# A two-layer graph kernel (GAT, then gated multi-head attention): how the small vectors are spread, where 1/std is applied, fillers on TensorE, one maximum transpose per graph, and a split last gate

## The edit

Six things change.

1. The vector a is loaded as one row of 2 KB, second in the list of loads, and a matmul with a row of ones spreads it over the partitions into a bank; VectorE reads it there.
2. In the first layer norm VectorE now writes max(x - mean, 0) without 1/std, and no longer waits for ScalarE there. 1/std is applied by ScalarE as it copies the product out (`scale=rstd`), since a positive factor of a row commutes with the ReLU and with the product. The copy of the transposed features needs no ReLU any more.
3. Matmuls whose result nobody reads (`keep_warm`, 512 columns each) stood 9 at the start. There are now 4, 2, 4 and, ahead of the third graph's sibling rows, 9 more.
4. The maxima of all 8 heads of a graph go into one pair of transposes and one copy: their parts lie in 4 of the 32 rows of each head's place, and the matmul that adds them picks its two rows by a selection matrix `sel` in place of ones. This leaves 4 pairs in place of 8; `scores_t` of the first 4 heads now waits for the maxima of all 8.
5. For the last graph the gate goes by tile: two banks, each tile's exponential, logarithm, product, sum and store by themselves, and the matmuls of the first half of the features issued ahead of the second half's.
6. The order of the calls on every engine, the banks, and what VectorE, ScalarE and GpSimd each take are laid out anew.

```diff
+        selc, sel = sb("selc", [P, FT], f32), sb("sel", [P, FT, P], f32r)
...
-        w0s, a0s = sb("w0s", [P, FT, F + 2], f32), sb("a0s", [P, 2, F], f32)
+        w0s, a0r = sb("w0s", [P, FT, F + 2], f32), sb("a0r", [1, 2 * F], f32)
...
-        NMW = sbs("NMW", FT, [P, T, P], f32)
-        NMT = sbs("NMT", FT, [P, N], f32r)
+        NMW, NMT = sbs("NMW", 2, [P, T, P], f32), sbs("NMT", 2, [P, N], f32r)
...
             def keep_warm(n, k):
+
+                if k in freed:
+                    pe.wait_ge(*freed[k])
                 for _ in range(n):
                     pe.matmul(banks[k][:, :], identb[:, :], identb[:, :].rearrange("p (a c) -> p a c", a=1).broadcast_to([P, 4, P]),
                               start=True, stop=True)
...
+            def vector_rows(k):
+
+                pe.wait_ge(a0_in, 16)
+                ps = take(k, "a0", wa_made, 1)
+                pe.matmul(ps[:, :], oner[0:1, :].bitcast(f32), a0r[:, :], start=True, stop=True).then_inc(a0_mm, 1)
...
-            def max_transposes(o, g, k):
-                pe.wait_ge(m_lo, FT * g + o + 1)
-                ps = take(k, ("m", o, g), m_out, FT * g + o + 1)
-                for t in range(T):
-                    last = pe.transpose(ps[:, t * P:(t + 1) * P], NMW[o][:, t, :], ident[:, :])
+            def max_transposes(g, k):
+                pe.wait_ge(m_lo, g + 1)
+                ps = take(k, ("m", g), m_out, g + 1)
+                for t in range(T):
+                    last = pe.transpose(ps[:, t * P:(t + 1) * P], NMW[g % 2][:, t, :], ident[:, :])
...
-                    pe.matmul(ps[r][:, :], oner[d, :], NMT[o][d, :].rearrange("p (a n) -> p a n", a=1).broadcast_to([DK, T, N]),
+                    pe.matmul(ps[r][:, :], sel[d, o, :], NMT[g % 2][d, :].rearrange("p (a n) -> p a n", a=1).broadcast_to([DK, T, N]),
...
-            def gate_x(g, k):
+            def gate_x(g, *ks):
+
                 if g == 0:
                     pe.wait_ge(w_lo[3], 1)
                     pe.wait_ge(bg_lo, 1)
                 pe.wait_ge(h_lo, g + 1)
-                ps = take(k, ("z", g), z_exp, g + 1)
-                pe.matmul(ps[:, :], oner[:, :], bgw[:, :].rearrange("p (a n) -> p a n", a=1).broadcast_to([P, T, F]), start=True, stop=False)
-                for t in range(T):
-                    s = slice(t * P, (t + 1) * P)
-                    split_products(ps[:, t * F:(t + 1) * F],
-                                   [(H2h[g][:, f, s], H2l[g][:, f, s], wgh[:, f, :], wgl[:, f, :]) for f in range(FT)],
-                                   start=False, stop=False)
-
-            def gate_c(g):
-                pe.wait_ge(c_out, FT * (g + 1))
-                if g == 0:
-                    pe.wait_ge(w_in[4], 16)
-                for t in range(T):
-                    for f in range(FT):
-                        last = pe.matmul(ring["z", g][:, t * F:(t + 1) * F], C[g % 2][:, f, t * P:(t + 1) * P], wgc[:, f, :],
-                                         start=False, stop=(t == T - 1 and f == FT - 1))
-                last.then_inc(z_mm, 1)
+                n = T // len(ks)
+                for i, k in enumerate(ks):
+                    ps = take(k, ("z", g, i), z_exp, upto(g, n * i + n - 1))
+                    pe.matmul(ps[:, 0:n * F], oner[:, :], bgw[:, :].rearrange("p (a n) -> p a n", a=1).broadcast_to([P, n, F]), start=True, stop=False)
+                    for t in range(n * i, n * i + n):
+                        s = slice(t * P, (t + 1) * P)
+                        ring["zt", g, t] = ps[:, (t % n) * F:(t % n + 1) * F]
+                        split_products(ring["zt", g, t], [(H2h[g][:, f, s], H2l[g][:, f, s], wgh[:, f, :], wgl[:, f, :]) for f in range(FT)],
+                                       start=False, stop=False)
+                ring["zn", g] = n
+
+            def gate_c(g, f=None):
+
+                for half in range(FT) if f is None else (f,):
+                    pe.wait_ge(c_out, FT * g + half + 1)
+                    if g == 0 and half == 0:
+                        pe.wait_ge(w_in[4], 16)
+                    for t in range(T):
+                        last = pe.matmul(ring["zt", g, t], C[g % 2][:, half, t * P:(t + 1) * P], wgc[:, half, :],
+                                         start=False, stop=(half == FT - 1 and (t + 1) % ring["zn", g] == 0))
+                        if half == FT - 1:
+                            last.then_inc(z_mm, 1)
...
-            keep_warm(9, 7); feature_transposes(0, 0); products(0, 0, 1); products(1, 0, 2); sibling_rows(0, 3)
-            feature_transposes(1, 4); products(0, 1, 5); products(1, 1, 6); graph_sum(0, 7); sibling_rows(1, 0)
-            feature_transposes(2, 1); products(0, 2, 2); bias_rows(3); products(1, 2, 4); feature_transposes(3, 5)
-            sibling_rows(2, 6); feature_transposes2(0, 7); products(0, 3, 0); graph_sum(1, 1); qk_product(0, 0, 2)
...
-            weighted(0, 3, 3, added=4); gate_c(2); c_transposes(2, 4); weighted(1, 3, 0, added=4); gate_x(3, 2)
-            c_transposes(3, 1); gate_c(3)
...
+            keep_warm(4, 0); vector_rows(0); keep_warm(2, 1); feature_transposes(0, 1); keep_warm(4, 2)
+            products(0, 0, 2); products(1, 0, 3); feature_transposes(1, 4); sibling_rows(0, 5); products(0, 1, 6)
+            feature_transposes(2, 7); products(1, 1, 1); products(0, 2, 0); products(1, 2, 2); sibling_rows(1, 3)
+            graph_sum(0, 4); feature_transposes(3, 5); keep_warm(9, 6); sibling_rows(2, 6); bias_rows(7)
+            graph_sum(1, 1); feature_transposes2(0, 3); products(0, 3, 4); products(1, 3, 0); qk_product(0, 0, 2)
+            qk_product(1, 0, 6); sibling_rows(3, 5); feature_transposes2(1, 1); values(0, 3)
...
+            scores_t(0, 3, 6, 4, 1, 5); weighted(1, 2, 7, added=4); scores_t(1, 3, 2, 3, 6, 4); gate_c(2)
+            weighted(0, 3, 1, added=4); c_transposes(2, 7); weighted(1, 3, 5, added=4); gate_x(3, 2, 3)
+            c_transposes(3, 6); gate_c(3, 0); gate_c(3, 1)
...
+            def selections():
+
+                dve.wait_ge(c_made, 7)
+                for o in range(FT):
+                    dve.reduce_sum(selc[:, o:o + 1], ident[:, :].rearrange("p (r d) -> p r d", d=DK)[:, :, o:o + FT + 1:FT],
+                                   axis=mybir.AxisListType.XY).then_inc(sel_made, 1)
+                dve.wait_ge(sel_made, FT)
+                for o in range(FT):
+                    dve.tensor_copy(sel[:, o, :], selc[:, o:o + 1].broadcast_to([P, P])).then_inc(sel_made, 1)
+
...
-                dve.wait_ge(a0_in, 16)
+                dve.wait_ge(a0_mm, 1)
                 for j in range(2):
                     for f in range(FT):
-                        last = dve.tensor_tensor_reduce(out=C[j][:, f, :], in0=w0s[:, f, 0:F], in1=a0s[:, j, :], scale=1.0, scalar=0.0,
+                        last = dve.tensor_tensor_reduce(out=C[j][:, f, :], in0=w0s[:, f, 0:F], in1=ring["a0"][:, j * F:(j + 1) * F], scale=1.0, scalar=0.0,
...
+            def features_out(g):
+                dve.wait_ge(h_t, g + 1)
+                if g >= 2:
+                    dve.wait_ge(wh_mm, T * (g - 1))
+                dve.tensor_copy(flat(HT[g % 2][:, :, :]), ring["h", g][:, :]).then_inc(h_out[g], 1)
...
             def normalise(k, g):
-                dve.wait_ge(ln_rstd[k], g + 1)
-                if k == 0 and g >= 2:
-                    dve.wait_ge(h_t, g - 1)
-                to = (XN1[g % 2], XN2[g])[k]
-                for t in range(T):
-                    last = dve.tensor_scalar(to[:, t, :], X[g][:, t, :], mv[:, k, g, t, 0:1], rstd[:, k, g, t:t + 1], ALU.subtract, ALU.mult)
+
+                if k == 0:
+                    dve.wait_ge(ln_mv[0], g + 1)
+                    if g >= 2:
+                        dve.wait_ge(h_t, g - 1)
+                    for t in range(T):
+                        last = dve.tensor_scalar(XN1[g % 2][:, t, :], X[g][:, t, :], mv[:, 0, g, t, 0:1], 0.0, ALU.subtract, ALU.max)
+                else:
+                    dve.wait_ge(ln_rstd[1], g + 1)
+                    for t in range(T):
+                        last = dve.tensor_scalar(XN2[g][:, t, :], X[g][:, t, :], mv[:, 1, g, t, 0:1], rstd[:, 1, g, t:t + 1], ALU.subtract, ALU.mult)
...
-            def max_parts(o, g):
-
-                dve.wait_ge(s_max, NH * g + HG * (o + 1))
-                if g == 0 and o == 0:
+            def max_parts(g):
+
+                dve.wait_ge(s_max, NH * (g + 1))
+                if g < 2:
                     dve.wait_ge(z_made, 3)
-                if g:
-                    dve.wait_ge(m_t, FT * (g - 1) + o + 1)
-                part = NMW[o][:, :, :].rearrange("p t (r d) -> p t r d", d=DK)
-                dve.tensor_copy(part[:, :, :, 0].bitcast(f32r), NM[g % 2][:, o, :, :]).then_inc(m_hi, 1)
-                dve.wait_ge(m_hi, FT * g + o + 1)
-                dve.tensor_tensor(part[:, :, :, 1], NM[g % 2][:, o, :, :], part[:, :, :, 0], ALU.subtract).then_inc(m_lo, 1)
+                else:
```

(95 more changed lines are left out.)

153 lines of the change are left out of this document (64 added, 89 removed).

## The computation

```python
h = relu(layernorm(x))
# layer 0, GAT
Wh = h @ W
e = leaky((Wh @ a1)[:, :, None] + (Wh @ a2)[:, None, :])
e = where(adj > 0, e, -9e15)
x = x + leaky(softmax(e, axis=1) @ Wh)
# layer 1, 8 heads of 32 features
h = relu(layernorm(x))
q, k, v = h @ Wq.T, h @ Wk.T, h @ Wv.T
attn = softmax(where(adj != 0, q @ k.T / sqrt(32), -inf), axis=-1)
c = attn @ v
gate = sigmoid(concat([c, h]) @ Wg.T + bg)
x = x + gate * h + (1 - gate) * c
```

## Where the time went without the edit

| what | value |
|---|---|
| time, median of 3 (lowest to highest) | 122.87 us (122.54 to 122.9) |
| the profiled execution's own time | 122.76 us |
| its span, slowest core (all cores) | 120.6 us (118.7 to 120.6) |
| PE busy | 104.2 us, 86% |
| DVE, ACT, POOL busy | 78.5, 63.3, 41.3 us |
| chain that ended last, by engine | PE 79%, DVE 5%, DMA 5%, ACT 5% |
| mean granted TensorE clock, core 6 | 0.936 of full speed |
| loads and stores | 6.03 MB |

### Its profile

How to read it: one execution, slowest core, us unless ns; L and a number is a source line. 1 busy time by engine, 2 the same in 40 slices (tenths; PEclk the granted TensorE clock), 3 DMA queues, 4 the chain that set the end, 5 groups by cost and what they waited for, 6 DMA issues and landing times.

```text
span 120.6 us, 2481 instructions; the slowest of 8 cores (118.7 to 120.6 us)
## 1 busy us (share of the span) xinstructions
PE 104.2 (86%) x887; PEld 74.7 (62%) x887; DVE 78.5 (65%) x283; ACT 63.3 (53%) x147; POOL 41.3 (34%) x47
## 2 busy tenths in 40 slices
PE   2925879948999999899999999999999999999800
PEld 1214557836798787656777655687797575577600
DVE  0427479759995799678693927629926884476641
ACT  4113566378575353859345747751214775685340
POOL 6070899389920040238603620400000423200400
PEclk9995555699999999999999999999999999999996
DMA  2779998300000000000000000000000020200022
GB/s 79 213 161 333 228 302 216 120 0 3 0 8 0 0 0 0 5 0 0 5 0 3 0 5 0 0 5 0 0 0 0 5 87 0 92 3 0 0 87 87
DMA packets 6283, 6.18 MB, mean 51 GB/s; under 512 B 512, under 2 KB 6144, under 8 KB 6272
## 3 DMA queue, kind: packets, MB, share of 16 engines
q1 hardware_dynamic: 6272, 6.03, 17.7%
HBM read 4.98 MB, written 1.05 MB: 50 GB/s over the span
## 4 chain that ended last, share of the span: by engine, by line
PE 79%; DVE 5%; DMA 5%; ACT 5%; issue 1%; SPq 1%; DVEq 0%
PE bank L162 8%; PE bank L222 7%; PE bank L178 7%; PE bank L137 7%; PE bank L262 7%; PE bank L139 6%; PE bank L138 6%; PE bank L242 6%; PE bank L301 6%; PE bank L250 6%; DMA a0s<-in_a 5%; PE bank L245 3%; PE bank L272 3%; PE bank L230 2%; PE bank L187 2%; PE bank L310 2%
## 5 line engine op out<-in xcount | busy, mean ns | idle before, releaser
L436 DVE CUSTOM_DVE_ANT_0 SM<-bank,MN 128x256 f32<-128x256 f32 x64 | 22.9, 420 | 7.0 <-PE bank L222 6.9
L590 ACT ACTIVATE PT<-bank 128x512 f32<-128x512 f32 x32 | 17.0, 601 | 10.4 <-PE bank L250 10.4
L684 POOL TENSOR_TENSOR PA<-PT 128x256 f32<-128x256 f32 x15 | 10.8, 738 | 24.1 <-ACT PT L590 24.1
L162 PE MATMUL bank<-w0s,HT 128*128 128x258 f32 x32 | 12.1, 529 | 5.9 <-DVE w0s L342 3.5
L162 PEld LDWEIGHTS bank<-w0s,HT 128*128 128x128 f32 x32 | 7.8, 260 | 8.7 <-DVE w0s L342 3.7
L454 DVE TENSOR_TENSOR PA<-PT 128x256 f32<-128x256 f32 x17 | 7.6, 445 | 7.4 <-ACT PT L590 6.9
L696 POOL TENSOR_TENSOR OUT<-D,XC 128x512 f32<-128x512 f32 x2 | 2.8, 1380 | 26.9 <-DVE D L480 26.9
L222 PE MATMUL bank<-KT,QT 32*128 32x256 f32 x128 | 9.1, 397 | 0.5 <-issue 0.5
L406 DVE TENSOR_SCALAR XN<-X,mv,rstd 128x256 f32<-128x256 f32 x16 | 7.1, 488 | 3.6 <-ACT rstd L531 3.5
L178 PE MATMUL bank<-WH,E 128*128 128x256 f32 x32 | 8.9, 428 | 0.3 <-issue 0.3
L262 PE MATMUL bank<-PT,V 128*32 128x256 f32 x128 | 8.6, 385 | 0.0
(11 more groups left out here) (113 smaller groups left out, 250.6 us busy)
## 6 DMA issues: line engine op xcount, KB each, us to landing
X<-in_x SPq DMA_DIRECT2D x4, 256.0 KB, 7.7
ADJT<-in_adjt SPq DMA_DIRECT2D x4, 256.0 KB, 9.0
ADJ<-in_adj SPq DMA_DIRECT2D x4, 256.0 KB, 8.7
out_dram<-OUT SPq DMA_DIRECT2D x4, 256.0 KB, 2.1
w0s<-in_w SPq DMA_DIRECT2D x1, 256.0 KB, 4.0
a0s<-in_a SPq DMA_DIRECT2D x1, 256.0 KB, 6.6
raw<-in_wq SPq DMA_DIRECT2D x1, 256.0 KB, 7.8
raw<-in_wk SPq DMA_DIRECT2D x1, 256.0 KB, 8.8
```

What stands on the lines that cost most here:

```text
L162: last = pe.matmul(ps[:, 0:F + 2], HT[g % 2][:, f, t * P:(t + 1) * P], w0s[:, f, :], start=(f == 0), stop=(f == FT - 1))
L436: last = dve.tensor_tensor_reduce(out=SM[u][:, t, :], in0=ring["s", u, g][:, t * N:(t + 1) * N], in1=MN[g][:, t, :], scale=-1.0, scalar=BI ...
L590: act.activation(flat(PT[u][:, :, :]), ring["st", u, g][:, :], ACT.Exp, scale=SCALE).then_inc(p_exp, 1)
L684: pool.tensor_tensor(PA[u][:, :], PT[u][:, 0, :], PT[u][:, 1, :], ALU.add).then_inc(p_add[FT * g + u // HG], 1)
```

## Measured

Change in run time: -7.0%.

The changed kernel takes 114.04 us (median of 4 runs, 113.62 to 114.6) against 122.87 us before: ratio 0.930, 95% interval 0.926 to 0.933, so 8.8 us or 7.0% faster. Now and then an execution of a kernel on all eight cores comes out some per cent slower, with the cores of one die at a lower granted clock than the others; the ratios here compare only executions without that. The forecast was 118.5 us with a range of 115.5 to 121.9 us.

A forecast was written before the change was run, and what follows sets the result against it. TensorE was taken to bound the kernel almost everywhere, waiting and slow until about 30 us, then saturated up to the tail. 2.3 + 1.2 + 1.0 + 0.6 = 5.1 us, 4.4 kept: 122.87 to 118.5 us, range 115.5 to 121.9.

The forecast's parts named there:

- The early start: Kernel start: with a as a 2 KB row and one matmul, first product at about 8 us, giving 2.3 us.
- The clock: TensorE's half-speed work of about 8.3 us would take about 4.1 us at full speed; 1.2 us counted.
- the forecast's first two terms: The early start before the first product, 2.3 us, and the clock on half-speed work, 1.2 us.
- The new order and the 1/std: ScalarE's link before the normalised tile goes, "for a little"; new order may lose early gain: 5.1 us kept as 4.4.
- The saturated stretch: Four pairs of maximum transposes go, 1.5 us; 0.4 us may return as first heads wait for all maxima: 1.0 us net.
- The tail: Last product and sum by tile: ScalarE and VectorE overlap, but each stage pays its start twice: 0.6 us.
- The way in which it would have ended slower: Clock still falls, fillers run at half speed on the path, first transposed scores wait for all maxima: 124.0 us; slower chance 0.08.

## Afterwards

### Why the prediction was wrong: the direction was right, the size half of what was measured

The forecast was 118.5 us with 115.5 as its lower bound; 114.04 us were measured. The main cause of the gain is that the first layer, up to the first graph's query product, no longer stands still and runs less of its work at the lower rate of TensorE. On the slowest cores that product starts at 27.6 us in place of 33.1 us with 1.07 us more work already done, which is 6.6 of the 8.4 us by which the span shrank. Apart from the wait of 2.1 us for the constants at the very start, TensorE waited for 7.2 us up to that product before and waits for 0.4 us after. The same matmuls take 4.3 us less there (15.5 us in place of 19.7 us). Of the 11 us so freed, 4.5 us are spent on more matmuls that nobody reads and on the one that spreads a. The two go together: with eight matmuls that nobody reads added to the kernel before and its other waits left, a core whose first two products ran at the full rate was only 2.5 us shorter than the slowest core of the kernel before.

**The early start, 2.3 us forecast: mis-sized, and one wait was overlooked.** The forecast took the first product to 8 us, with W0's load and the reductions deciding. It starts at 9.35 us, against 10.47 us. Without the four matmuls ahead of it, it started at 8.62 us on six of the eight cores, and there it waited last for ScalarE's copy of the transposed features, which the forecast had not named. With only the vector loaded as a row, on the kernel before, 1.4 us were gained, and on the slowest core the first product started at 10.26 us, since VectorE's list had a mask ahead of the reductions whose load landed at 8.4 us. The step that failed here is what was named as ending the wait next, without a look at what stands ahead in the queue of VectorE, and at ScalarE's copy. The changed kernel has moved that mask.

**The clock, 1.2 us forecast: right in kind, probably too small; no run isolates it in the changed kernel.** The forecast reckoned that half-speed work held 4.1 us that the full rate would give back, and counted 1.2 us of them. The same matmuls do take 4.3 us less. What that is worth depends on what stands behind them. In the kernel before it was little: eight matmuls that nobody reads, put ahead of the first product, gained 0.6 us, the vector as a row and four such matmuls together 2.4 us (ratio 0.980), where the forecast's first two terms made 3.5 us, and a core with both products at the full rate took 118.1 us against 120.6 us of the slowest. In the changed kernel it is all of it, as far as its first product shows: it took 3.22 us on one core and 2.00 us on another of the same execution, and their spans were 112.2 and 110.9 us.

**The new order and the 1/std, counted "for a little": the step that missed most.** The forecast named the link to ScalarE without a price, named the order of loads and calls only as a risk, and took 0.7 us off for it. Putting 1/std back into VectorE's normalisation cost 1.8 us, with 5.2 us of waits of VectorE for ScalarE; the old order of the loads cost 1.3 us, with waits for the features of 3.5 us in place of 1.5 us on one core; both together 3.0 us, part of which is a fall of the granted clock to 0.50 on the slowest cores that neither brought alone. The trace of the kernel before had the links: in its first 33 us TensorE waited 2.5 us for the transposed features and 0.6 us for the normalised tile, VectorE 2.7 us for 1/std and 3.9 us for a graph's features. What is left of the 6.6 us, about 1.2 us (6.6 less 2.4 and 3.0), belongs to the new order of the calls, to the clock or to parts that overlap; no run isolates it.

**The saturated stretch, 1.0 us forecast: right in size, its cause not tested.** From the query product to the end of the last gate it shrank by 1.9 us, of which 1.07 us is a product moved ahead, so 0.8 us. The 16 maximum transposes became 8, and the wait of the first heads for all eight maxima does not show in TensorE's list of waits. No run puts the second pair of transposes back.

**The tail, 0.6 us forecast: too small.** From the end of the last gate's matmuls to the end of the span 6.5 us became 5.6 us, and with the last gate in one piece the changed kernel took 1.9 us more. Each stage does pay its start twice, but the first tile's exponential starts ahead of the end of the second tile's last matmuls, which the forecast left out.

**The way in which it would have ended slower** (the clock falls, the matmuls that nobody reads, fillers, run at half speed on the path) came true in one part only: the first ten fillers and the matmul that spreads a do run at half speed, and the first product waits 0.7 us for the last four (9.35 us, against 8.62 us without these four and the nine). That was small beside the gain.

By these runs the sum is 2.4 us (row and fillers) + 3.0 us (1/std and loads) + 0.8 us (saturated stretch) + 1.4 to 2.2 us (split gate) = 7.6 to 8.4 us of 8.8 us. The parts were measured from both ends, on the kernel before and on the changed one, and the clock is in the first two of them, so the sum is a check and not an account.

The Trainium skill, "TensorE: Matmul & The Clock Gate", in "HAM oscillation — how this bites in real kernels", says that waits between bursts of matmuls let the clock fall and that later work then starts slow. The trace of the kernel before agrees on core 6: its transposes took 0.66 us for four, then came 3.46 us idle, and the product behind them ran at the lower rate, 3.82 us for eight matmuls at a granted clock of 0.50. Core 4, idle for 2.89 us, shows nothing either way, since its transposes had taken 1.12 us and so were at the lower rate already.

### What to carry to other kernels

When a stage is full of short waits in a chain through three engines, price each link by itself, and ask of each what ends it next once its first cause is gone: in this kernel the wait for the spread vector hid a wait for a mask that stood ahead in VectorE's list. Applying a positive row factor after the product instead of before it took ScalarE off VectorE's way to the normalised tiles, for 1.8 us, and issuing the features of all graphs ahead of the weights that are needed later gave 1.3 us. Two cores of one execution that differ in the rate of the same matmuls give its price without a run, but by their durations and not by the column of the granted clock: 1.22 us in the first product became 1.3 us of the span where no wait stood behind it. Fill the waits first, then count the rate in full.

### What the runs showed of the hardware that was not expected

**The granted clock reads 1.00 while matmuls run at half rate.** In the changed kernel it is 1.00 throughout the first 20 us. Yet the same filler of 512 columns takes 0.43 us in the chain of waits at 7.84 us (4 in 1.71 us) and 0.22 us later on:

```profile
20.57 1.94 PE bank L154 x9
```

512 columns in 0.43 us are the 1.2 GHz level and in 0.22 us the 2.4 GHz level. TensorE had worked from 2.14 us on; on core 2 the product at 9.35 us took 3.22 us for eight matmuls, on core 4 it took 2.00 us, so the rate rose within that product on the one and by its start on the other. In the kernel before, core 4 read 1.00 throughout while its first product ran at half rate (3.81 us for eight). The column has to be checked against durations at the start of a kernel. The Trainium skill, "TensorE: Matmul & The Clock Gate", section "Seeing it yourself", warns that the recorded events of the clock are not always reliable, and this case agrees.

**The kernel without thirteen of the matmuls that nobody reads (the four ahead of the first product and the nine) took 128.99 us against 114.04 us**, by a third level of the granted clock, 0.81, from 34 us to the end on four of the eight cores. There the mask matmuls of 512 columns showed a median of 437 ns against 379 ns on a core without it. The Trainium skill, "TensorE: Matmul & The Clock Gate", section "Seeing it yourself", names a limiter of peak current that holds a ratio of 13/16, which is 0.81, under dense matmuls, and says that it takes a whole die. The level agrees. The whole die agrees in three of the five executions (cores 4 to 7, mean clock 0.84 to 0.85); in the other two it held cores 0 and 1 of one die and 4 and 5 of the other, while in the profiled one their neighbours stood at 1.00 from 34 us on. Without the nine alone it did not come in four executions (114.49 us), but these were on another chip. Why the kernel without both groups should bring it was not settled: no run left out only the four, and none repeated it on a second chip.
